# Attention on one core: each group's fold moved behind the next products of p and V

## What was changed

The fold of a group still comes at least three iterations after its last quad and at least two after the fold before, but is now moved on to the first such iteration that has products of p and V. It directly follows these. The turn of the fold and the additions move with it, and `rows_at` is laid anew around them. `together` is moved up, as it is now called earlier. The order of the folds is as before.

```diff
+    def together(n):
+
+        _, _, g, q = quads[n]
+        if q == g or (q % 2 == 0 and q < g - 1):
+            return []
+        return [n - 1, n] if q % 2 else [n]
+
     fold_after, turn_in = {}, {}
     for n in range(RUN - 1):
         if diagonal(n):
             at = max([n + FOLD_LAG] + [f + 2 for f in fold_after])
+            while at < RUN and not together(at):
+                at += 1
             if at + 2 < RUN:
                 fold_after[at], turn_in[at + 1] = n, n
     tail = [n for n in range(RUN) if diagonal(n) and n not in fold_after.values()]
-
-    def together(n):
-
-        _, _, g, q = quads[n]
-        if q == g or (q % 2 == 0 and q < g - 1):
-            return []
-        return [n - 1, n] if q % 2 else [n]
```

More of the change, by code:

```diff
@@ L1021, in attend @@
     ahead_groups = sum(at < AHEAD for at in ends)
[L1023 to L1029, removed]
     def together(n):
@@ L1036, in together @@
         return [n - 1, n] if q % 2 else [n]
+    fold_after, turn_in = {}, {}
+    for n in range(RUN - 1):
+        if diagonal(n):
+            at = max([n + FOLD_LAG] + [f + 2 for f in fold_after])
+            while at < RUN and not together(at):
+                at += 1
+            if at + 2 < RUN:
+                fold_after[at], turn_in[at + 1] = n, n
+    tail = [n for n in range(RUN) if diagonal(n) and n not in fold_after.values()]
     def group(n):
```

## The program it belongs to

```python
qkv = jnp.einsum('bsd,ed->bse', hidden_states, w_qkv) + b_qkv     # S = 4096, D = 512, H = 16, hd = 32
q = q * cos + _rotate_half(q) * sin
k = k * cos + _rotate_half(k) * sin
scores = jnp.einsum('bhqd,bhkd->bhqk', q, k) / norm
scores = jnp.where(causal, scores, mask_value)
attn = jax.nn.softmax(scores, axis=-1)
out = jnp.einsum('bhqk,bhkd->bhqd', attn, v)
...
x = x + _L0_attn_ref(xn, L0_attn_w_qkv, L0_attn_b_qkv) + _L0_ffn_ref(xn, L0_ffn_w_gate_up, L0_ffn_w_proj)
```

## The kernel as it stood

| what | value |
|---|---|
| time, median of 3 (lowest to highest) | 3144.47 us (3143.13 to 3146.14) |
| the profiled execution: its own time, its span | 3144.61 us, 3142.8 us |
| TensorE busy, share of the span | 3042.2 us, 97% |
| VectorE, ScalarE, GpSimd busy | 2006.5, 1688.2, 1921.7 us |
| chain of waits: TensorE, VectorE, ScalarE | 57%, 5%, 1% |
| in that chain: mx L1173, st L1196, pv L1212, pmax L1372 | 17%, 16%, 13%, 4% |
| mean granted clock of TensorE | 0.982 |

### One profiled run, no edit

How to read it: one execution, slowest core, us unless ns; L and a number is a source line. 1 busy time by engine, 2 the same in 40 slices (tenths; PEclk the granted TensorE clock), 3 DMA queues, 4 the chain that set the end, 5 groups by cost and what they waited for, 6 DMA issues and landing times.

```text
span 3142.8 us, 60711 instructions
## 1 busy us (share of the span) xinstructions
PE 3042.2 (97%) x23035; PEld 2131.1 (68%) x23056; DVE 2006.5 (64%) x4114; ACT 1688.2 (54%) x3501; POOL 1921.7 (61%) x1178
## 2 busy tenths in 40 slices
PE   7999699999999999999999999999999999999998
PEld 5676588888888856666666666666666666666664
DVE  7999733333333377777677676777776777777762
ACT  5666333333333336666666666666666666666665
POOL 0000022222222248988989889889898898898897
PEclk9999899999999969999999999999999999999999
DMA  6787551111111412313213223132132231331300
GB/s 245 271 292 286 217 196 47 27 53 53 53 53 53 47 34 35 52 25 46 44 29 48 39 39 46 27 45 49 22 51 39 35 48 29 41 53 25 46 11 15
DMA packets 255772, 225.34 MB, mean 72 GB/s; under 512 B 210171, under 2 KB 211195, under 8 KB 246300
## 3 DMA queue, kind: packets, MB, share of 16 engines
q1 hardware_dynamic: 255516, 221.90, 29.0%
HBM read 133.24 MB, written 88.08 MB: 70 GB/s over the span
## 4 chain that ended last, share of the span: by engine, by line
PE 57%; DVE 5%; ACT 1%; issue 1%; POOL 0%; DVEq 0%; POOLq 0%
PE mx L1173 17%; PE st L1196 16%; PE pv L1212 13%; DVE pmax L1372 4%; PE misc L1235 3%; PE misc L1241 2%; DVE yh L1399 1%; PE misc L1231 1%; PE misc L1224 1%; PE st L1199 1%; PE mx L1176 1%; PE misc L1257 1%; ACT p L1327 1%; PE misc L1248 1%; PE misc L1183 0%
## 5 line engine op out<-in xcount | busy, mean ns | idle before, releaser
L1372 DVE TENSOR_REDUCE pmax<-mx 128x1 f32<-128x512 f32 (+3 forms) x2304 | 1349.6, 636 | 563.9 <-PE mx L1173 503.1
L1327 ACT ACTIVATE p<-st 128x512 f32<-128x512 f32 (+3 forms) x2304 | 1144.3, 583 | 752.5 <-PE st L1196 568.9
L1434 POOL TENSOR_TENSOR acc<-acc,p 128x1024 f32<-128x1024 f32 x544 | 1293.6, 2378 | 56.5 <-POOL acc L1434 27.0
L1173 PE MATMUL mx<-cols 96*128 96x512 f32 (+3 forms) x2304 | 940.7, 413 | 19.3 <-DVE pmax L1372 11.6
L1196 PE MATMUL st<-cols 98*128 98x512 f32 (+3 forms) x2304 | 944.1, 412 | 5.5 <-ACT p L1327 3.7
L1196 PEld LDWEIGHTS st<-cols 98*128 98x128 f32 x2304 | 438.2, 190 | 293.4 <-issue 198.4
L1173 PEld LDWEIGHTS mx<-cols 96*128 96x128 f32 x2304 | 443.3, 193 | 175.6 <-DVE pmax L1372 108.6
L1212 PE MATMUL pv<-p,vh 128*32 128x512 f32 x3584 | 440.0, 602 | 0.0
L862 PE MATMUL gu<-m_x_hi,cols 128*128 128x512 f32 x1024 | 399.8, 390 | 20.0 <-DMA cols<-w_ternary 20.0
L863 PE MATMUL gu<-m_x_lo,cols 128*128 128x512 f32 x1024 | 399.5, 390 | 0.0
L917 POOL COPY sqa<-sq 128x512 f32<-128x512 f32 x8 | 4.9, 612 | 631.5 <-ACT sq L903 631.5
(11 more groups left out here) (122 smaller groups left out, 3515.7 us busy)
## 6 DMA issues: line engine op xcount, KB each, us to landing
cols<-qk_split SPq DMA_DIRECT2D x192, 256.0 KB, 4.8
qk_split<-e_hi SPq DMA_DIRECT2D x64, 256.0 KB, 2.7
qk_split<-e_lo SPq DMA_DIRECT2D x64, 256.0 KB, 3.1
wq<-w_mlp SPq DMA_DIRECT2D x8, 1536.0 KB, 7.9
w_ternary<-wqo SPq DMA_DIRECT2D x16, 768.0 KB, 5.8
xg<-x SPq DMA_DIRECT2D x8, 1024.0 KB, 9.2
v_tokens<-vt SPq DMA_DIRECT2D x32, 256.0 KB, 6.3
xn_split<-x_hi SPq DMA_DIRECT2D x8, 1024.0 KB, 7.0
```

The lines of the kernel that those rows point to most:

```text
L1173: last = pe.matmul(mx[p % BANKS][:, 0:w], qst[b][0:ROWS, q], kst[b][0:ROWS, kc * G:kc * G + w], start=True, stop=kc < g)
L1327: act.activation(pt[n % RING][:, j, w], st[(TPG * n + j) % BANKS][:, w], ACT.Exp, scale=SCALE).then_inc(p_ready, 1)
L1372: dve.reduce_max(pmax[k % 2][:, t, kc:kc + 1], mx[p % BANKS][:, 0:w], axis=AX.X).then_inc(mx_read, 1)
L1434: own.step(pool.tensor_tensor(out, a, b, ALU.add))
```

## Expected

TensorE was taken to bound the attention part; 25 us of saved switches less 13 us taken back gave 12 us off 3144.5, so 3132 us, range 3116 to 3149 (faster 0.68, same 0.17, slower 0.15).

## Timing with the edit

Change in run time: +1.9%.

The changed kernel takes 3202.84 us (median of 4, 3202.01 to 3204.72); the kernel before took 3143.8 us beside it (3142.8 to 3146.14). The ratio is 1.0188, with a 95% interval of 1.017 to 1.0205: 59 us slower, where 12 us faster had been forecast. The profiled execution took 3204.72 us, with a span of 3202.9 us.

A forecast was written before the change was run, and what follows sets the result against it.

The forecast's parts named there:

- TensorE bounds the attention part, so its own sequence is what counts: Attention part: TensorE busy 128.88 of 130 us, VectorE 94, GpSimd 113, so only TensorE's order of work counts.
- The change moves folds, and rows follow: Each head's eight folds: three already stood behind products of p and V, afterwards all eight; moved rows were given no term.
- the strongest way to the other side: Longer runs of scores wait for VectorE and ScalarE's exponentials, 2.2 us a head, 35 us, giving 3154 us; slower 0.15.
- The clock stays at its full level: Attention part: the profile before showed TensorE's granted clock at 1.00; the forecast had no term for a lower clock.
- A lone fold costs 0.32 us in switches, and 79 joined folds give 25 us at most: Folds between scores: switches cost 0.10, 0.11 and 0.11 us, so 0.32 us per fold, 79 folds, 25 us at most.
- the loss of 0.1 us for each of the pairs 2 and 3, and 10 and 11: Iterations 2 and 3, 10 and 11: each pair may lose 0.1 us, part of the 0.8 us a head taken back.
- VectorE takes some back where iterations 26 to 28 run without a pause: Iterations 26 to 28: twelve maxima plus a fold's additions take some 0.6 us more than TensorE needs.
- The net of switches and VectorE is 12 us: Whole run: 25 us saved in switches less 13 us taken back (0.8 us a head) leaves 12 us off 3144.5.

## Afterwards

### Why the prediction was wrong

A head is 36 iterations of TensorE, counted from 0, and its eight groups are told here by their place in the order. The kernel took 3202.84 us, where 3132 (3116 to 3149) had been forecast against 3144.5. The main cause of the measured outcome: moving the fold of the second group in the order from iteration 17 to 19 frees iteration 18, the planner of the rows then turns the negated maxima of the seventh group there instead of at iteration 24, and GpSimd has not negated them yet. TensorE waits 2.7 to 3.0 us in each of the 16 heads (44.9 us in the trace) and runs at a lower clock after it. With every fold and every row left as in the changed kernel, and only GpSimd's negation of that group put ahead of one sum of p, the kernel took 3123.38 us instead of 3202.84: 79.5 us, all of it in iterations 18 (2.98 us) and 19 (1.99 us). Turning those maxima at 24 again, with GpSimd's order untouched, took 3140.45 us; there the eighth group's maxima are turned at 27, and a new wait of 1.16 us a head for VectorE's additions takes some 15 us back. About half of these 15 us are the wait itself, some 0.5 us a head, and the other half the lower clock that followed it in three heads of the profiled execution.

Point by point:

- *TensorE bounds the attention part, so its own sequence is what counts.* This is the step that failed. It was true of the kernel before (129 of 130 us busy), but GpSimd was busy for 113 of these 130 us, and its program puts this negation behind sums of p, so TensorE, which asked for it earlier, got it late. The negation stood behind its sums: the maxima were ready at 1326.22 us, GpSimd took them up at 1333.03, TensorE asked at 1330.9. The Trainium skill, "PSUM — Partial Sum Buffer", section "Engine vs sequencer instructions", says that GpSimd's queue is strictly first in, first out. The trace agrees: two short operations of 0.2 us waited behind 4.9 us of sums, from 1327.50 to 1332.75 with the gap between.

- *The change moves folds, and rows follow.* The sum held only the folds. The description of the change said that the rows are laid anew around them, and the new places could be worked out: the rows of the seventh group from 24 to 18, three iterations behind their last maximum. The trace of the kernel before even had the price: there, in the second head, GpSimd ended this negation at 1331.37 us, and TensorE's iteration 18 began at 1331.27. The changed kernel comes to iteration 18 some 4.7 us earlier in the head than that, and asks at its end, 2.0 us on: 2.7 us before the negation is done, if GpSimd keeps its pace. It did, to within 0.1 us. Nothing of this was in the forecast, nor in the strongest way to the other side, which was longer runs that wait for VectorE (3154 us). TensorE's recorded idle time on VectorE's maxima even went from 11.6 to 8.1 us in the changed kernel, and with the same long runs, but no wait for GpSimd, the kernel was faster than before.

- *The clock stays at its full level.* It was taken for granted. In the changed kernel the granted clock is 0.97 to 0.99 through attention. After the wait at 1330.9 to 1333.6 us it was 0.61 and 0.54 in the next two stretches of 4 us, with products of 512 columns in 0.43 us instead of 0.23 to 0.24. That is the lower of the two levels, 1.2 GHz against 2.4; from 1340 on the granted clock was 1.00 again. The mean loss is 1.99 us a head, 32 us of the 79.5; it is gone when the wait is gone. With only the second to fourth group's folds moved, the same wait was 1.97 us in the first head and at most 1.04 us in the others: iteration 19 took 7.89 us at the lower clock in the first and 6.36 to 6.40 us in the others. The Trainium skill, "TensorE: Matmul & The Clock Gate", section "Wait — 56ns, not 53.3ns?", gives 426.7 ns from start to start at 512 columns for the lower level and 215.7 ns for the full one. The trace agrees on the first (0.42 to 0.43 us); at the full level this kernel has 0.235 us, which is more than the page's figure.

- *A lone fold costs 0.32 us in switches, and 79 joined folds give 25 us at most.* The direction was right; no run here measures a switch by itself, and of the loss of 0.1 us for each of the pairs 2 and 3, and 10 and 11, that was taken off nothing shows. Where a fold was moved one iteration on and nothing else interfered, a head gained 1.09 us (fold 2 to 3) and 1.00 us (10 to 11). Of this only 0.25 and 0.39 us lie in the iterations up to the fold (1 to 3, and 10 and 11), and these no longer hold the fold's turn of about 0.2 us, which went to the next iteration. The greater part lies in iterations 4 and 5 (6.88 to 6.04 us) and 12 and 13 (6.80 to 6.20 us), although they took in the turn. What else changed in them is that VectorE's additions come in the iteration that ends in products of p and V, instead of the one ahead of it. In the kernel before, TensorE's products for the maxima waited for VectorE in iterations 5 and 13, just behind these additions (8.9 us of idle time recorded in the whole run, and single products 0.3 us late); with the folds moved these waits are gone, and with the folds at 2 and 10 left alone they stay. That the products of p and V are what hides the additions was not tried alone. The forecast did not have this gain, and "at most" was wrong for it.

- *VectorE takes some back where iterations 26 to 28 run without a pause.* Right in kind, too small in size. The forecast said 0.6 us a head. With the wait gone, the three iterations were 0.89 us longer than before although a switch, which the forecast put at 0.32 us, was saved, so about 1.2 us. With the folds of the second to fourth group left in place, so that no additions fall into this run, they were only 0.19 us longer (and have one turn of about 0.2 us fewer).

- *The net of switches and VectorE is 12 us.* With the wait gone it is 20 us (3143.19 to 3123.38). With the folds of the second to fourth group left where they were it is 28.5 us, 3114.71 us, which is the best of all the kernels measured: the one move that caused the harm was also worth next to nothing, 0.16 against 0.09 us a head in iterations 16 to 25, and it put the additions into iterations 26 to 28.

What stays open: no run took the lower clock away and left a wait of 2.7 us, so that the clock fell because of the wait rests on the two coming and going together, from kernel to kernel and from head to head in one of them. Why a wait of 1.16 us was followed by the lower clock in some heads and not in others is not shown. And the sum of the wait, the clock and the switches was also tried on a kernel with only the second to fourth group's folds moved. It took 3200.0 us where that sum gave 3219, because TensorE came to iteration 18 some 2 us later and so waited only 0.7 to 1.0 us in all heads but the first, and because two lone folds, at 27 and 29, now waited 1.16 and 0.93 us for VectorE's additions. That the loss there is nearly as large is a coincidence of other waits, not a confirmation of the sizes.

### What to carry to other kernels

When a schedule is laid out by a program, run the planner for both versions and list every event that moves, not only the ones that the diff names; then, for each event that moves earlier, look up in the trace when its input was ready, on the engine that makes it. A helper engine that was busy 87% of the time, and took its work in program order, was as good as full for an engine that asked a few microseconds earlier. And ask of each moved event where its follow-up work lands: here additions just ahead of work that doesn't need VectorE cost TensorE no recorded wait, and additions in the middle of a run of scores did.

### What the runs showed of the hardware

Each standstill of TensorE of 2.7 to 3.0 us in the changed kernel was followed by a stretch at the lower clock. After the first head's wait, which ended at 1206.44 us, products of 512 columns stood 0.43 us apart and the granted clock was 1.00 again from 1210 on; after the second head's, which ended at 1333.64, it was 1.00 from 1340 on. A shorter and a longer stretch alternate from head to head: iteration 19 took 7.9 us in the odd heads and 9.1 to 9.5 us in the even ones, against 6.6 without the wait. So a wait of 45 us in all cost 32 us more.

Shorter standstills were followed by the lower clock sometimes. In the kernel with only the second to fourth group's folds moved, the one of 1.97 us was; of the fifteen of 0.70 to 1.04 us ahead of iteration 19 none was; and of the fifteen of 1.16 us ahead of a lone fold one was, in the sixth head. In the kernel that turned the seventh group's maxima at 24, three of its fifteen standstills of 1.16 us were (0.99, 0.99 and 0.97 in their stretches of 130 us), and its executions spread from 3128.35 to 3143.2 us with mean clocks from 0.983 to 0.977, where those of the other kernels stayed within about 4 us.
